# A decoder layer on one core: a router in passes of 12 and 4 token tiles, output products between projection chunks, and a rearranged first batch

## The chip, the core and the metric

The kernel runs on one core of a Trainium2 chip. The core has TensorE (PE) for matrix products, VectorE (DVE), ScalarE (ACT) and GpSimd (POOL) for elementwise work, SyncE (SP) as a further issuer of transfers, and 16 DMA engines. The metric is the device time in microseconds of one execution; lower is better. The kernel is written by hand engine by engine: each engine has its own list of instructions, runs it in order, and waits on semaphores for the others.

## What is computed

A decoder layer over x of 4 batches x 512 tokens x 512 features, cut to what matters:

```python
# 1: causal attention, 16 query heads, 4 key/value heads of 32, rotary embedding
xn = layernorm(x)
q, k = rope(xn @ wq + bq, xn @ wk + bk); v = xn @ wv + bv
x = x + softmax_causal(q k^T / sqrt(32)) v @ wo + bo
# 2: a sigmoid gate of a context (512 x 128 per batch) against the row
x = x + 0.6 * sigmoid(ctx@wi + (ctx@wj)^T + b) + 0.4 * layernorm(x)
# 3: mixture of 8 experts (the best 2 per token) and a shared expert
h = layernorm(x)
s = softmax(h @ gate^T); w, idx = top_k(s, 2), weights normalised
y = sum over the 2 experts e of w_e * (silu(h@w1e[:, :352]) * (h@w1e[:, 352:])) @ w2e
x = x + y + (silu(h@sw1.T) * (h@sw2.T)) @ sw3.T
```

Each float32 product is made of three float16 products: high x high, high x low and low x high.

## The kernel before

**Attention.** The four batches go through one loop body (`batch(b)` on each engine). PE first attends batch b (`attend`: 32 pairs of transposed scores, L1626; the exponentials on ACT, L890; masks on POOL, L682; products with the values, L1612). Then it makes batch b+1's projections (`project`, L1533: five chunks of 128 columns, 12 products each, in the order keys, then four chunks of queries; `project_values`, L1545), the context terms of batch b (`context`, L1562 and L1564), and then the four output products of batch b (`output`, L1656, 12 products for a tile of 128 tokens). Beside the output tiles it computes the first 20 of 48 rows of scores of batch b+1 (`row_scores`, L1589 and L1591; `LEAD` is 20), of which DVE takes the maxima (`row_maxima`, L1149). The list `BESIDE_OUT` says which rows follow which output tile: 0 to 4, 5 to 10, 11 to 13, 14 to 19.

**The exchange between projection and scores.** DVE rotates each chunk (`rotate`, L1115 to L1129, with a shuffle L1118 that frees the PSUM bank for the next chunk but one) and ACT copies the high half (L838). When the keys are ready SP issues 12 small transfers that stack them (`load_stacks`, L509), and when the first two query chunks are ready, 24 more (L515); the first 12 of these are needed by the first row of scores. After row 13 of the list, the negated maxima of the first group of heads are turned (L1579), copied by ACT (L878) and sent by SP into the stack (`load_negmax`, L521), and the first pair of transposed scores of `attend` waits for them.

**The residual.** SP loads x again (`load_xr`), POOL adds the output bias with an accumulating transfer (`add_bias`, L675), and DVE adds each output product to it (`add_output`, L1179), which waits for that transfer (`xrb_ok`).

**The first batch.** ACT scales the projection weights to their high half (L938, L939) ahead of the normalisation of x (L822); PE turns x (L1513) into PSUM banks 6 and 7 alternately, ACT takes the high half (L829) and DVE the low half (L1103). DVE makes the low half of the weights (L1344) and, after its 20 rows of maxima, that of the output weights (L1359), for which the first exponentials wait. POOL loads the first expert weights (L689) when the query stack is in.

**Expert weights.** The weights of shared and routed experts are loaded in float32 to `stage`. The first ones in halves of 2816 and 1536 columns: ACT makes the high half (L908) and scales the stage (L934), POOL subtracts (`low_part`, L696) and issues the next load. Two halves fall after each attention batch, the last two in the shared tiles 1 to 3. The last four experts come in 12 pieces (`load_piece` on SP, L556; `high_piece` on ACT, L928; `low_piece` on DVE, L1236): `EARLY_UNIT` and `LATE_UNIT` say at which shared tile, before or after the gate product, a piece is converted.

**Shared tiles, then routed tiles.** PE runs 16 shared tiles (iteration i: turn the activation of tile i-1, L1724; `up` of tile i, L1713; `down` of tile i-1, L1734), ACT copies the result of tile i-2 to one of four buffers (L1027) and POOL adds it to the output (`add_shared`, L749); for the copy of tile 7 and later, the buffer's earlier transfer must have landed, which is that of four tiles before. The 39 routed tiles follow in the same way with gathered rows.

**The router**, in two passes of 8 tiles: logits (PE, L1671), best two (`best_two`, DVE, L1244 to L1262, with 8 `MAX8` and 8 `FIND_INDEX8`), exponentials (`pair_exps`, ACT), weights (`weigh_pairs`), counts (PE, L1745, L1746), ranks (`rank_pairs`, one dependent addition a tile, L1294) and places (`place_pairs`, L1300 to L1307). Then POOL scatters the pairs' token numbers to DRAM: two indirect transfers a tile (`scatter`, L755), with an `add_shared` after each group of `SCATTERED`. When both passes' scatters have landed SP loads the tables of the routed tiles (`load_meta`, L562), and POOL gathers the rows (`gather`, L765). In the last attention batch, pass 0's `best_two` stands on DVE ahead of the output additions.

## Time and profile before

| | us |
|---|---|
| median of 3 runs (lowest, highest) | 800.91 (799.89, 804.48) |
| the profiled execution, its own time | 801.11 |
| its span in the profile | 799.3 |
| first batch, up to the first transposed scores | 0 to 67.57 |
| attention of batches 1, 2, 3 begins | 164.62, 260.07, 355.70 |
| shared tiles begin | 424.91 |
| routed tiles begin | 550.32 |
| last matrix product | 786.9 |

The profile counts us from the start of the span. Busy times are sums over an engine; `[idle before <-releaser]` in a timeline row is the time for which the engine stood still ahead of it and what ended that. `PEclk` is the granted clock of TensorE as a share of its full speed: 1.00 is 2.4 GHz and 0.50 is 1.2 GHz. SPq is SP's queue, where a row is the issuing of transfers, not their movement.

### The profile page before, as it was taken

Reading aid. Unit: us, or ns where it says so; the run is one execution under the profiler, and the core shown is the slowest. Engines: PE = TensorE matmul, PEld = TensorE weight load, DVE = VectorE, ACT = ScalarE, POOL = GpSimd, SP = SyncE. Lnnn points to the kernel's source line nnn. Section 1 sums busy time; section 2 is a strip of 40 time slices with the busy share of each in tenths; the row PEclk is TensorE's granted clock in tenths of the full one; section 3 lists DMA queues with packets and bytes.
Section 4 is the critical chain, followed back from the end, with each engine's and each line's share of the span. In section 5 each row is a group of like instructions: output and inputs, shape, how many; then the busy total and the mean of one; then the engine's idle time right before and its main releaser. Section 6 shows DMA issues by size and latency. Waiting matters only on the chain.

```text
span 799.3 us, 13847 instructions
## 1 busy us (share of the span) xinstructions
PE 675.0 (84%) x4632; PEld 357.9 (45%) x4633; DVE 442.1 (55%) x986; ACT 321.5 (40%) x490; POOL 320.3 (40%) x376
## 2 busy tenths in 40 slices
PE   1858998799877898777987699698999999999993
PEld 1323444344343333433344365354556666666561
DVE  4866848489887898875888857352111111111110
ACT  4113573255535674444656454352222222222221
POOL 2001441525405344052545618855444544545422
PEclk9966999899989999898989999999999999999997
DMA  7233034600545106348317579998989888899843
GB/s 244 71 84 145 2 107 99 178 2 3 177 104 154 55 15 148 84 138 204 76 41 191 171 189 84 152 187 157 165 122 138 131 128 147 120 139 136 124 60 40
DMA packets 110435, 94.15 MB, mean 118 GB/s; under 512 B 70768, under 2 KB 85104, under 8 KB 110384
## 3 DMA queue, kind: packets, MB, share of 16 engines
q1 hardware_dynamic: 93328, 51.24, 30.2%
q0 software_dynamic: 17056, 42.25, 27.7%
q8 instruction: 30, 0.49, 0.3%
q14 instruction: 21, 0.17, 0.1%
HBM read 43.31 MB, written 23.53 MB: 84 GB/s over the span
## 4 chain that ended last, share of the span: by engine, by line
PE 49%; DVE 23%; POOL 7%; issue 6%; DMA 5%; SPq 4%; ACT 4%; ACTq 0%; DVEq 0%; POOLq 0%
PE ps L1713 19%; PE ps L1734 10%; DVE W L1149 8%; PE ps L1656 5%; POOL metad L755 4%; PE ps L1612 4%; PE ps L1589 3%; PE ps L1626 2%; PE ps L1724 2%; SPq L515 2%; DVE arena L1118 2%; DVE arena L1127 1%; DVE arena L1115 1%; DMA W<-arena 1%; PE ps L1533 1%
## 5 line engine op out<-in xcount | busy, mean ns | idle before, releaser
L1713 PE MATMUL ps<-W,arena 128*128 (+1 forms) x1032 | 161.2, 313 | 5.0 <-issue 4.7
L1149 DVE TENSOR_REDUCE W<-ps 128x1 f32<-128x384 f32 (+3 forms) x176 | 106.6, 636 | 35.8 <-PE ps L1591 34.5
L1713 PEld LDWEIGHTS ps<-W,arena 128*128 128x128 f16 x1032 | 100.4, 97 | 56.4 <-issue 7.6
L1734 PE MATMUL ps<-W,arena 128*128 (+3 forms) x495 | 118.0, 383 | 7.7 <-DVE arena L1443 7.6
L682 POOL TENSOR_SCALAR_AFFINE_SELECT W<-W 128x256 f32<-128x256 f32 x128 | 54.0, 429 | 131.1 <-ACT W L890 129.9
L1438 DVE SCALAR_TENSOR_TENSOR arena<-ps,arena 128x352 f32<-128x352 f32 x55 | 28.8, 524 | 140.3 <-ACT arena L1016 135.4
L890 ACT ACTIVATE W<-ps 128x1024 f32<-128x1024 f32 (+3 forms) x128 | 83.1, 704 | 45.9 <-PE ps L1626 45.2
L1589 PE MATMUL ps<-arena,W 96*128 96x128 f16 (+3 forms) x256 | 70.2, 334 | 27.2 <-DVE W L1149 13.7
L1612 PE MATMUL ps<-W 128*32 128x128 f32 (+3 forms) x1024 | 82.7, 441 | 9.4 <-DVE arena L1163 5.6
L696 POOL TENSOR_TENSOR W<-stage,W 128x2816 f16<-128x2816 f32 (+1 forms) x10 | 43.5, 4350 | 86.1 <-ACT stage L934 86.0
L1443 DVE TENSOR_TENSOR arena<-ps,arena 128x384 f16<-128x384 f32 x55 | 30.6, 557 | 83.7 <-ACT arena L1009 83.6
L1016 ACT ACTIVATE arena<-ps 128x352 f32<-128x352 f32 x55 | 25.5, 464 | 124.9 <-PE ps L1713 124.9
L1734 PEld LDWEIGHTS ps<-W,arena 128*128 128x128 f16 (+1 forms) x495 | 48.0, 98 | 61.3 <-DVE arena L1443 7.9
L778 POOL DMA_INDIRECT out<-arena x39 | 61.9, 1587 | 19.9 <-DMA out<-arena 11.6
L1533 PE MATMUL ps<-W 128*128 128x512 f16 x240 | 56.3, 392 | 4.9 <-DVE arena L1118 3.8
L1009 ACT ACTIVATE arena<-ps 128x384 f16<-128x384 f32 x55 | 26.9, 488 | 80.9 <-PE ps L1724 80.4
L1626 PE MATMUL ps<-W,arena 98*128 98x512 f16 (+3 forms) x256 | 50.0, 313 | 7.7 <-DMA W<-arena 6.4
L1589 PEld LDWEIGHTS ps<-arena,W 96*128 96x128 f16 x256 | 23.4, 103 | 73.0 <-DVE W L1149 49.1
L765 POOL DMA_INDIRECT arena<-h16d,arena x39 | 41.2, 1057 | 25.1 <-issue 11.0
L1656 PE MATMUL ps<-W 128*128 128x512 f16 x192 | 49.2, 414 | 1.4 <-POOL W L670 1.4
L1713 PE MATMUL ps<-W 128*128 128x352 f16 x288 | 47.8, 325 | 1.0 <-DVE W L1179 1.0
L1591 PE MATMUL ps<-W 128*128 128x128 bf16 (+2 forms) x176 | 47.3, 269 | 0.0
(169 smaller groups left out, 896.0 us busy)
## 6 DMA issues: line engine op xcount, KB each, us to landing
stage<-in_w POOLq DMA_DIRECT2D x6, 1408.0 KB, 7.0
W<-W SPq DMA_DIRECT2D x96, 64.0 KB, 2.0
W<-in_x SPq DMA_DIRECT2D x5, 1024.0 KB, 5.7
stage<-in_w POOLq DMA_DIRECT2D x6, 768.0 KB, 6.3
out<-arena SPq DMA_DIRECT2D x17, 256.0 KB, 2.0
stage<-in_w SPq DMA_DIRECT2D x6, 704.0 KB, 8.2
out<-arena POOLq DMA_DIRECT2D x16, 256.0 KB, 7.6
arena<-in_x SPq DMA_DIRECT2D x3, 1024.0 KB, 5.8
```

The lines of the kernel that those rows point to most:

```text
L682: pool.affine_select(out=blk, in_=blk, compare_op=ALU.is_ge, fill=0.0, base=0, pattern=[[0, 2], [1, P]], channel_multiplier=-1).then_inc(m ...
L778: pool.indirect_dma_start(out[:, :], token_of(i), y_buffer(y_slot(j)), None, compute_op=ALU.add)\
L890: a.activation(pT[:, u % 4, :, 0:n], ps[:, 2 * (u % 2):2 * (u % 2) + 2, 0:n], ACT.Exp, scale=SC)\
L1149: v.tensor_reduce(m[:, g, t, h:h + n], ps[:, 7 - i % 2, 0:n * w].rearrange("p (h w) -> p h w", h=n), AX.X, ALU.max).then_inc(m_ok, 1)
L1533: ins = pe.matmul(ps[:, PROJ_BANK[k], :], wpart[:, kc, c * P:(c + 1) * P], xpart[:, kc, :], start=(n == 0), stop=(n == 3 * KC - 1))
L1589: pe.matmul(ps[:, bank, j * w:(j + 1) * w], Qst[0:96, REP * g + h + j, t * P:(t + 1) * P], Kst[0:96, g, 0:w], start=(j == 0), stop=False)
L1591: ins = pe.matmul(ps[:, bank, 0:n * w].rearrange("p (h w) -> p h w", h=n)[:, :, t * P:w], identb, mk.unsqueeze(1).to_broadcast([P, n, P]), ...
L1612: ins = pe.matmul(ps[r * DK:(r + 1) * DK, bank, P * j:T], left, pT[:, (2 * q + r // 2) % 4, r % 2, 0:n], start=(j == 0), stop=(j == NT - 1 ...
L1626: ins = pe.matmul(ps[:, 2 * (u % 2) + i, 0:T - P * j], Kst[0:98, c, P * j:P * (j + 1)], Qst[0:98, REP * c + 2 * r2 + i, P * j:T], start=Tr ...
L1656: ins = pe.matmul(ps[:, t, :], opart[:, c, t * P:(t + 1) * P], wpart[:, c, :], start=(n == 0), stop=(n == 3 * KC - 1))
L1713: ins = pe.matmul(ps[:, 1 + 2 * k + g, 0:FF], src[:, xpart + c, :], w_cols(off, part * W1N + c * 2 * FF + g * FF, FF), start=(n == 0), sto ...
L1734: ins = pe.matmul(ps[:, DN_BANK[k], :], left[0:r, k, c, :], w_cols(off, 2 * W1N + part * W2N + c * D, D, r), start=(n == 0), stop=(n == 8))
```

## The change

- **First batch.** DVE makes the high half of the projection weights (one scaling of 128 x 3072) after the statistics of x; ACT starts with the normalisation. PE turns the four tiles of x into four banks, so that none waits for another's copy. The low half of the weights comes in two parts. The stack transfers are shared between the queues of SP and ACT, 18 each. The low half of the output weights moves from DVE to POOL (ACT scales their stage in place for it), and POOL issues the first expert loads only when the first negated maxima have landed.
- **Outputs between chunks.** `output(b, 0)` and `output(b, 1)` stand behind the fourth and the fifth projection chunk of batch b+1, and the two additions on DVE behind `rotate` 3 and 4. After the context come output 2, the first third of output 3, rows 0 to 2, the second third, rows 3 to 5, the last third, and rows 6 to 19.
- **Router.** Passes of 12 and 4 tiles. `best_two(0)` moves from the last attention batch to shared tile 4, its exponentials likewise, `weigh_pairs(0)` to tile 5, `rank_pairs(0)` and `place_pairs(0)` to tile 6, ahead of the gate product. Pass 1 follows in tiles 8 and 9. POOL's wait for the stored rows (`st_out`) moves from ahead of the scatters to ahead of the gathers. Scatter groups: four of 3 tiles, then two of 2.
- **Pieces.** The last two of the 12 pieces (10 and 11) are issued by SP behind the wait for the scatters and behind four table loads each. Pieces 2 and 6 to 9 change places in the lists. POOL's subtractions are cut into 8 and 4 instructions.

```diff
-BESIDE_OUT = [range(0, 5), range(5, 11), range(11, 14), range(14, LEAD)]
+BESIDE_OUT = (range(0), range(0, 3), range(3, 6), range(6, LEAD))
...
-PARTS = ((0, 2 * NT), (2 * NT, TT))
-SCATTERED = (((0, 1), (2, 3), (4, 5), (6, 7)), ((8, 9), (10, 11, 12), (13, 14, 15)))
-EARLY_UNIT = {11: 6, 13: 9}
-LATE_UNIT = {5: 0, 6: 1, 7: 2, 8: 3, 9: 4, 10: 5, 11: 7, 12: 8, 13: 10, 14: 11}
+PARTS = ((0, 3 * NT), (3 * NT, TT))
+SCATTERED = (((0, 1, 2), (3, 4, 5), (6, 7, 8), (9, 10, 11)), ((12, 13), (14, 15)))
+EARLY_UNIT = {7: 2, 11: 7}
+LATE_UNIT = {5: 0, 6: 1, 7: 3, 8: 4, 9: 5, 10: 6, 11: 8, 12: 9, 13: 10, 14: 11}
+LOW_CUTS = (8, 4)
...
+        def load_keys(eng, c):
+            k_hi, k_lo = qk_hi[32 * c:32 * c + 32, 4, :], qk_lo[32 * c:32 * c + 32, 4, :]
+            for at, src in ((0, k_hi), (32, k_hi), (64, k_lo)):
+                eng.dma_start(Kst[at:at + 32, c, :], src).then_inc(kst_in, 16)
+        def load_queries(eng, g, r):
...
-                for c in range(KVH):
...
+                share = 2 if b == 0 else 1
+                for c in range(KVH // share):
+                    load_keys(sp, c)
                 for g in range(0, KVH, 2):
                     sp.wait_ge(rope_ok, 5 * b + g + 3)
...
+                    for r in range(REP // share):
+                        load_queries(sp, g, r)
...
-            for u in range(3, n_units):
+            for u in range(3, n_units - 2):
                 load_piece(u)
             sp.wait_ge(table_ok, 2)
             for part, (lo, hi) in enumerate(PARTS):
                 sp.wait_ge(sc_out[part], 32 * (hi - lo))
-            for i in range(META_SEMS):
-                load_meta(i)
+            for half in range(2):
+                for i in range(META_SEMS // 2):
+                    load_meta(half * (META_SEMS // 2) + i)
+                load_piece(n_units - 2 + half)
...
-                pool.tensor_tensor(w_cols(s * WN, dst + n, n), stage[:, o:o + n], w_cols(s * WN, dst, n),
-                                   ALU.subtract).then_inc(wlo_ok, 1)
+                for at in range(0, n, n // LOW_CUTS[h]):
+                    ins = pool.tensor_tensor(w_cols(s * WN, dst + n + at, n // LOW_CUTS[h]), ...
+                ins.then_inc(wlo_ok, 1)
...
+            pool.wait_ge(wo_hi_ok, 2)
+            pool.tensor_tensor(wo_lo, wo_stage, wo_hi, ALU.subtract).then_inc(wo_ok, 1)
+            pool.wait_ge(wqkv_ok, 2)
+            pool.wait_ge(nm_in, 32)
...
+            def first_rope():
+                for k in range(5):
+                    a.wait_ge(rot_ok, k + 1)
+                    a.activation(qk_hi[:, CHUNK[k], :], t1[:, k % 2, :], ACT.Copy).then_inc(rhi_ok, 1)
+                    if k == 1:
+                        a.wait_ge(rope_ok, 1)
+                        for c in range(KVH // 2, KVH):
+                            load_keys(a, c)
+                    if k >= 3:
+                        a.wait_ge(rope_ok, 2 * k - 3)
+                        for r in range(REP // 2, REP):
+                            load_queries(a, 2 * (k - 3), r)
...
+            v.wait_ge(wqkv_in, 48)
+            v.tensor_scalar(wqkv_hi.rearrange("p k n -> p (k n)"), stage[:, 0:KC * NQKV], WSCALE, None, ALU.mult)\
+                .then_inc(wqkv_hi_ok, 1)
...
# DVE, batch(b)
                     if has(b, 1):
                         rotate(b + 1, k)
+                        if k >= 3 and k < 5:
+                            add_output(b, k - 3)
...
# PE, project(b)
                     ins.then_inc(proj_ok, 1)
+                    if b >= 1 and k >= 3:
+                        for part in range(3):
+                            output(b - 1, k - 3, part)
...
# PE, shared tiles
                 up(0, i, i % 2, turned(i))
-                if i == 1:
+                if i == 5:
                     count_experts(0)
-                if i == 4:
+                if i == 3:
+                    logits(2 * NT, 3 * NT)
+                if i == 7:
                     pe.wait_ge(rank_ok, 1)
-                    logits(2 * NT, 3 * NT)
-                if i == 6:
                     logits(3 * NT, TT)
```

## Rows read from the trace of the kernel before

**Rows 1.** The page: shares of the chain that ended last.
```profile
PE 49%; DVE 23%; POOL 7%; issue 6%; DMA 5%; SPq 4%; ACT 4%; ACTq 0%; DVEq 0%; POOLq 0%
```

**Rows 2.** Windows: stretch, length, busy us of each engine (instructions), granted clock, DMA share, GB/s.
```profile
49.70:64.50 14.80, 13.06 (x52) 4.17 (x52) 11.30 (x21) 0.59 (x1) 1.83 (x2) 0.50 0.52 160
...
142.90:152.00 9.10, 7.88 (x31) 3.29 (x31) 4.15 (x8) 2.15 (x2) 8.78 (x3) 0.64 0.51 130
```

**Rows 3.** Timeline of all engines, first batch: start us, length us, engine, line, operation.
```profile
13.88 2.91 ACT L822 ACTIVATE W<-W 128x512 f32<-128x512 f32 x4
...
20.82 3.57 PE L1533 MATMUL ps<-W 128*128 128x512 f16 x8 [0.73 <-DVE W L1103]
...
31.69 8.73 SPq L509 DMA_DIRECT2D arena<-W  x12
...
40.47 15.37 SPq L515 DMA_DIRECT2D W<-W  x24
...
49.70 0.58 PE L1589 MATMUL ps<-arena,W 96*128 96x128 f16 x4 [7.29 <-DMA W<-W]
...
57.95 1.83 POOL L689 DMA_DIRECT2D stage<-in_w  x2 [41.07 <-DMA W<-W]
```

**Rows 4.** Chain that ended last, whole span: start us, length us, what; end of first batch.
```profile
61.81 5.63 DMA W<-arena
```

**Rows 5.** Timeline of PE, between batches 0 and 1.
```profile
126.68 2.76 PE L1533 MATMUL ps<-W 128*128 128x512 f16 x12 [0.50 <-DVE arena L1118]
...
133.21 1.51 PE L1545 MATMUL ps<-W 128*128 128x128 f16 x24 [1.75 <-DVE arena L1118]
...
142.92 0.59 PE L1589 MATMUL ps<-arena,W 96*128 96x128 f16 x4 [3.79 <-DMA W<-W]
...
158.36 0.39 PE L1579 MATMUL ps<-W 128*8 128x128 f16 x4 [0.61 <-DVE W L1149]
```

**Rows 6.** Timelines of DVE and POOL, same place: maxima, bias transfer, subtractions.
```profile
151.51 3.61 DVE L1149 TENSOR_REDUCE W<-ps 128x1 f32<-128x384 f32 x6
...
120.71 1.37 POOL L675 DMA_DIRECT2D arena<-W  x1
142.27 5.52 POOL L696 TENSOR_TENSOR W<-stage,W 128x2816 f16<-128x2816 f32 x1 [20.18 <-ACT stage L934]
...
148.89 3.11 POOL L696 TENSOR_TENSOR W<-stage,W 128x1536 f16<-128x1536 f32 x1
```

**Rows 7.** Timeline of DVE, shared tiles 0 to 3: small instructions that take long.
```profile
429.89 3.80 DVE L1076 TENSOR_SCALAR W<-W 128x4 int32<-128x4 int32 x1
...
449.68 2.98 DVE L1075 TENSOR_SCALAR W<-W 128x4 f32<-128x4 f32 x1
...
453.70 4.08 DVE L1082 SCALAR_TENSOR_TENSOR W<-W 128x4 f32<-128x4 f32 x1
...
459.65 1.57 DVE L1294 TENSOR_TENSOR W<-ps,W 128x8 f32<-128x8 f32 x8
```

**Rows 8.** Timeline of POOL, shared tiles: wait for stored rows, first and last scatter.
```profile
475.97 0.23 POOL L789 IOTA arena<- 128x16 int32 x2 [17.11 <-DMA h16d<-arena]
...
477.68 1.07 POOL L755 DMA_INDIRECT metad<-arena  x1 [0.31 <-issue]
...
527.91 0.96 POOL L755 DMA_INDIRECT metad<-arena  x1 [0.30 <-issue]
```

**Rows 9.** Timelines of ACT, SP and PE, shared tiles: piece 10, table loads, first routed tile.
```profile
532.85 1.38 ACT L928 ACTIVATE W<-stage 128x1408 f16<-128x1408 f32 x1 [0.27 <-DMA stage<-in_w]
...
535.96 8.12 SPq L562 DMA_DIRECT2D arena<-metad  x8
...
550.32 3.75 PE L1713 MATMUL ps<-W,arena 128*128 x24 [2.92 <-issue]
```

**Rows 10.** Line 556 (SP's piece loads), its answer: time from issue to landing.
```profile
DMA to landing us min/median/max: 4.6/8.2/21.9
```

**Rows 11.** The page, DMA issues: the bias transfer; count, size each, median us to landing.
```profile
arena<-W POOLq DMA_DIRECT2D x3, 1024.0 KB, 8.3
```

More of the change, by code:

```diff
@@ L1413, in batch @@
                     x3_post(b - 1)
-                if not has(b, 1):
-                    best_two(0)
-                for t in range(NT):
-                    add_output(b, t)
-                    if not has(b, 1) and t == 1:
-                        for k in range(NT):
-                            low_rows(b - 1, k)
-                    if has(b, 1):
-                        for i in BESIDE_OUT[t]:
-                            row_maxima(b + 1, i)
+                if has(b, 1):
+                    add_output(b, 2)
+                    for part in range(3):
+                        for i in BESIDE_OUT[part]:
+                            row_maxima(b + 1, i)
+                    add_output(b, 3)
+                    for i in BESIDE_OUT[3]:
+                        row_maxima(b + 1, i)
+                else:
+                    for t in range(NT):
+                        add_output(b, t)
+                        if t == 1:
+                            for k in range(NT):
+                                low_rows(b - 1, k)
             v.wait_ge(g_in, 16)
@@ L1536, in project @@
                     ins.then_inc(proj_ok, 1)
+                    if b >= 1 and k >= 3:
+                        for part in range(3):
+                            output(b - 1, k - 3, part)
             def project_values(b):
@@ L1645, in attend, with output @@
                 products(QUADS - 1)
-            def output(b, t):
-                if t == 0:
+            def output(b, t, part):
+                if t == 0 and part == 0:
                     pe.wait_ge(oTp_ok, KVH * b + KVH)
@@ L1695, in batch @@
                 context(b)
[L1696 to L1700 removed]
+                if has(b, 1):
+                    for part in range(3):
+                        output(b, 2, part)
+                    for part in range(3):
+                        for i in BESIDE_OUT[part]:
+                            row_scores(b + 1, i)
+                        output(b, 3, part)
+                    for i in BESIDE_OUT[3]:
+                        row_scores(b + 1, i)
+                else:
+                    for t in range(NT):
+                        for part in range(3):
+                            output(b, t, part)
             batches(pe, batch)
```

92 lines of the change are left out of this document (41 added, 51 removed).

## The prediction

> **What bounds the kernel now.** I read the chain of waits first, then windows by stage, then the timelines of the engines at the places that the diff touches. PE holds 49% of the chain and DVE 23%, POOL, the DMA and "issue" 18% together [rows 1]: PE is the bound inside long stretches, and what is to be had lies in the seams. There are three kinds of seam.
>
> First, the start. The first row of scores stands at 49.70, after 7.29 us in which PE waits for stacked queries; SP takes 8.73 us to issue 12 key transfers and 15.37 us for 24 query transfers [rows 3]. PE then runs at half clock to 64.5 [rows 2], and the transfer of the negated maxima takes 5.63 us, because the 2.2 MB of expert weights issued at 57.95 [rows 3] fly beside it [rows 4]. Second, the three gaps between attention batches, from the last projection to `attend`. PE waits 0.50 and 1.75 us for DVE inside the projections and 3.79 us for the stacks, then falls to a granted clock of 0.64 [rows 2, 5]. Third, shared tiles to routed tiles: small DVE instructions last 3 to 4 us beside POOL's subtractions [rows 6, 7]; POOL waits 17.11 us for the stored rows, scatters without a pause, SP reads the tables at 535.96, and PE waits 2.92 us at the first routed tile [rows 8, 9]. The 39 routed tiles behind it are PE's and stay as they are.
>
> **Part 1, the first batch.** ACT no longer scales weights before the normalisation. It began at 13.88 [rows 3], and the statistics were ready at 12.3; the four-bank turns let it run through, so the projection begins near 17.6 instead of 20.82 [rows 3], 3 us earlier. DVE's new scaling of 128 x 3072 costs 3 us at most (no more than the 3.35 us of the two-input instruction on the same tile) and lies where DVE waited. The stacks: with 6 + 12 transfers on either queue, keys take 6 x 0.73 = 4.4 us, and the first 12 queries 6 x 0.64 = 3.8 us instead of 7.7. On ACT the key issues hold the copy of chunk 2 by about 1.5 us, and DVE with it by 0.8 us. First row at 44.5 if the queues do not disturb each other, at 47 if they share one issuer; I take 45.7, 4 us earlier. Behind it the 20 rows still run at half clock, 14.8 us [rows 2]. The maxima's transfer now has no expert load beside it: 2.5 us instead of 5.63, which takes 3 us off. Sum: **-7 us** (-4 to -9). The output weights' low half on POOL is done before the first exponentials, since POOL needs 2048 columns at the 1.9 ns that rows 6 give ((5.52 - 3.11) / 1280), 4 us, from about 52.
>
> **Part 2, outputs between chunks.** Nothing is removed from PE: 48 products move, 12 a tile, 2.76 us like a chunk's 12 [rows 5]. Between batches 0 and 1, output 0 follows the fourth chunk and fills the 0.50 us, output 1 follows the fifth and fills most of the 1.75 us; the context ends near 139 instead of 136.4. Output 2 and a third of output 3 then end at 142.5, just ahead of the stacks at 142.92 [rows 5], which SP's 24 issues set and which do not move. So of the 28.3 us from 136.4 to 164.6, rows and two thirds of one output remain behind 142.9. There DVE is the bound: 6 maxima in 3.61 us [rows 6], 20 rows about 12 us, with the remaining addition, the first row and a few bubbles 14.5 us: PE is done at 157. But then the transfer of the maxima, issued near 154, is late next: row 13 came at 158.36 and moves to about 154, and POOL's expert loads, at 148 and 152 now, move back to 150 and 155 by the cuts and fly beside it. At the contended 5.6 us [rows 4] it lands at 160, alone at 157.5. I take 159.6: **-5 us**. Between batches 1 and 2 and 2 and 3 the stacks were no wait (the first rows followed output 0 at once), the rows start 0.8 us earlier and everything from there is 17 us instead of 20.4: **-3.7 us** each (-2 to -5). Cover: `add_output` 0 waits for the bias transfer issued at 120.71 [rows 6], which takes 8.3 us to land [rows 11], 129 to 130.4; DVE asks at 131.9. If that cover is gone, DVE's rotation, queries and values queue behind it, and each us late is a us lost. Sum of three gaps: **-12.4 us** (-5 to -17).
>
> **Part 3, cutting POOL's subtractions.** A DVE instruction that meets one waits to its end: 3.80, 2.98 and 4.08 us instead of 0.17 [rows 7], 10.4 us of stall. A cut of 352 columns takes 0.2 + 352 x 0.0019 = 0.87 us and the whole 7.0 instead of 5.52 us. The statistics are a chain of some 14 dependent small instructions, and each can meet the next cut; while 8 cuts run, about 8 of them get through. So the end of the chain moves little: -1.5 us, bounds 0 and -9 (all stalls gone, less what PE has beside them).
>
> What the row shows is a wait for a whole instruction; the Trainium skill, SBUF — State Buffer, section "Who interferes with whom", says the same of the port pair that DVE and GpSimd share, an exclusive lock for the length of the instruction, and that two SBUF inputs on DVE suffice against a POOL instruction that reads SBUF. By that rule every link of this chain can wait once for each cut, which speaks against a large gain; were only the first link caught, the sum would be 7 us lower.
>
> **Part 4, the router.** The scatters began at 477.68, held by the store and not by the router, whose first pass was placed at 470.5. Now pass 0 takes 12 tiles and starts a tile later: `best_two` after gate 4 (4.4 us for 12 tiles; 3.45 us for 8), weights in tile 5, ranks (12 x 0.197, from 1.57 us for 8 [rows 7]) and places in tile 6, 4 us. Tile 6's part began near 475.7; with the exponentials' table loads on ACT (+1.1) and part 3 (-1.5) it ends near 481. The scatters thus begin **3.5 us later**, not earlier. POOL's list is the same 32 scatters, one addition fewer ahead of the last: 50 us from first to last [rows 8]. Landed 7 us later: SP goes on at 538 instead of 535.96.
>
> What is late next is new. Piece 10 was issued at about 525 and converted at 533 in tile 13, with 0.27 us of waiting [rows 9]. Now SP issues it behind the scatters and four tables at 1.0 us [rows 9]: 542.3, and it lands by 549 to 551 (8.2 us [rows 10]). ACT waits for it in tile 13, and behind it are queued its copies for tiles 13, 14 and 15, the gates and the results; DVE and PE wait for these. From the landing: high part 1.4, low part 1.6, copy and low activation 0.6, down 13, up 15 and its gate, piece 11 (issued 4.5 us after piece 10), down 14: 11 us. The first routed tile starts at 560.8 instead of 550.32 [rows 9]: **+10.5 us** (+6 with both loads at 4.6 us, +15). The 2.92 us of waiting for the gathered rows are inside this.
>
> **Sum.** 801.1 (span 799.3 + 1.8 around it) - 7 - 12.4 + 10.5 = 792.2; that execution stands 0.2 us above the median 800.91, so 792 us.
>
> **Rivals.**
> - *ACT is not held by piece 10*: if the shared tiles, which wait for their buffers' transfers, come so late that piece 10 is there, only the later scatters remain: 801.1 - 19.4 + 1 = 782.7. For it: PE already waits in tiles 9 to 12. Against: tile 13 was at 531, 18 us ahead of the landing.
> - *The gaps are bound by transfers as before*: maxima beside the expert loads hold `attend` and the queues of SP and ACT share one issuer: -1.5 for each gap, -3 for the start, +10.5: 804. Rows 4 speak for the first, nothing shown for the second.
> - *Slower*: pieces 10 and 11 land in 21.9 us as the slowest did [rows 10], beside gathers and additions. From a landing over 17 us (8.2 + 9) the kernel is slower than before; at 21.9: 792 + 14 = 806. Against: 21.9 was seen beside scatters, which are over then.
> - *The cuts free DVE*: several links pass between two cuts, tiles 1 to 4 are 7 us earlier, and the scatters too: 785. For it: POOL's fixed 0.2 us an instruction; against: the links are dependent and 0.2 us apart.
>
> A rule of the Trainium skill bears on the start: DMA: Bandwidth & Descriptors, "Issuing engines are not separate DMA queues", says that issuing from several engines saves only the sequencer's time. Here that time is what rows 3 show as the wait; by the rule the halves go at full speed and the first row stands at 44.5, and with one shared issuer at 47; no row of this trace has transfers of ACT.
>
> **How the numbers follow.** Forecast 0.45, with its own range 787 to 798; piece 10 no wait 0.20; gaps bound 0.13; slow landings 0.12; cuts 0.10. Within 0.5% is 796.9 to 804.9, about what a measurement here can tell from no change. Faster: 0.45 x 0.93 + 0.20 + 0.10 = 0.72; same: 0.03 + 0.13 = 0.16; slower 0.12. A range of 781 to 804 leaves out the slow landings and some of the ends, under 2 in 10.
>
> **What would show it.** The first transposed scores at 60.5 (was 67.57), `attend` 1 at 152.6, 2 at 244.5, 3 at 336.7, up 0 near 406; a window between the batches at full clock; no wait of DVE at `add_output` 0. Then scatters from 462, the first table load at 519, ACT waiting some 15 us for piece 10, the first routed tile at 542. Wrong, if ACT shows no such wait, if the scatters begin before 458, or if `attend` waits for the maxima as long as it saved.

## The result, and the profile after

The changed kernel takes 801.29 us (median of 20 runs, 796.51 to 805.73); the kernel before, measured beside it, takes 805.06 us (20 runs, 798.35 to 811.68). The ratio is 0.9956, interval [0.9935, 0.9978]: faster by 0.44%, about 3.5 us, where 1.1% was forecast. Single executions scatter by some 4 us: the profiled one of the changed kernel took 802.71 us, that of before 801.11. So I compare positions inside the profiles to see where time went, and ratios to see how much.

The page of the changed kernel, its head and the shares of the chain that ended last, against [rows 1]:

```profile
span 800.9 us, 13893 instructions
...
PE 48%; DVE 21%; SPq 7%; POOL 7%; issue 5%; DMA 5%; ACT 5%; ACTq 1%; POOLq 0%; DVEq 0%
```

The timeline of all engines in the first batch, changed kernel, against [rows 3, 4]:

```profile
12.14 2.93 ACT L841 ACTIVATE W<-W 128x512 f32<-128x512 f32 x4 [10.04 <-DVE W L1130]
...
17.53 15.09 PE L1573 MATMUL ps<-W 128*128 128x512 f16 x60 [0.78 <-DVE W L1136]
...
27.17 3.81 SPq L497 DMA_DIRECT2D arena<-W  x6
28.52 4.05 ACTq L497 DMA_DIRECT2D arena<-W  x6
...
35.40 3.93 ACTq L503 DMA_DIRECT2D W<-W  x6
...
41.23 0.38 PE L1632 MATMUL ps<-arena,W 96*128 96x128 f16 x4 [2.99 <-DVE W L1169]
...
48.85 4.05 POOL L723 TENSOR_TENSOR W<-W 128x2048 f16<-128x2048 f32 x1 [32.08 <-ACT W L978]
49.72 3.21 DVE L1188 TENSOR_SCALAR W<-W 128x16 f16<-128x16 f32 x1
...
58.24 1.92 PE L1669 MATMUL ps<-W,arena 98*128 98x512 f16 x4
```

The projection starts 3.3 us earlier, and the first row of scores stands at 41.23, 8.5 us earlier; what it waits for is now DVE's values, not the stacks, since ACT and SP each issue six transfers in 3.8 to 4.1 us side by side. ACT's issuing still has a share in that wait: its six query issues end at 39.33, only then does it copy the last chunk, and DVE waits 1.41 us for this copy ahead of the values. At the first transposed scores the lead is 9.3 us (58.24 against 67.57). The last line but one is the first sign of what follows: a 128x16 instruction that takes 0.17 us when alone lasts 3.21 us, to the end of POOL's new subtraction of the output weights (48.85 + 4.05 = 52.90).

Then the batches. Windows over the whole core, cut at the first transposed scores of a batch and at the first projection of the next: attention, gap, attention, gap, attention, gap. Kernel before (columns as in rows 2), then the changed one:

```profile
67.57:115.51 47.94, 44.12 (x413) 20.04 (x413) 29.80 (x68) 30.45 (x50) 19.52 (x38) 0.93 0.12 32
115.51:164.62 49.11, 39.00 (x222) 18.39 (x219) 33.11 (x62) 13.41 (x13) 14.48 (x8) 0.93 0.50 132
164.62:210.72 46.10, 41.53 (x414) 18.94 (x413) 39.82 (x87) 32.77 (x54) 20.35 (x38) 1.00 0.12 40
210.72:259.44 48.72, 39.59 (x223) 19.52 (x220) 39.55 (x84) 18.30 (x21) 14.46 (x8) 0.93 0.54 143
259.44:306.65 47.21, 41.94 (x414) 18.78 (x413) 41.55 (x91) 32.88 (x54) 20.92 (x38) 1.00 0.20 67
306.65:355.70 49.05, 39.58 (x223) 19.73 (x220) 39.91 (x84) 18.30 (x21) 15.49 (x15) 0.93 0.45 115
```

```profile
58.24:106.47 48.23, 44.43 (x414) 20.10 (x413) 30.87 (x71) 30.43 (x50) 21.32 (x40) 0.92 0.25 81
106.47:152.14 45.67, 37.46 (x222) 17.95 (x219) 36.69 (x63) 13.40 (x13) 15.88 (x18) 0.91 0.54 141
152.14:201.58 49.44, 45.71 (x413) 20.02 (x413) 38.54 (x86) 32.75 (x54) 20.89 (x38) 0.91 0.13 43
201.58:248.15 46.57, 37.67 (x223) 17.96 (x220) 42.00 (x85) 17.15 (x19) 15.84 (x18) 0.91 0.55 143
248.15:297.37 49.22, 45.51 (x413) 20.06 (x413) 40.89 (x90) 33.79 (x57) 21.82 (x38) 0.91 0.19 65
297.37:343.51 46.14, 37.55 (x222) 17.94 (x219) 41.65 (x84) 16.72 (x19) 16.87 (x25) 0.91 0.48 121
```

The gaps shrink by 3.4, 2.2 and 2.9 us, 8.5 together. But attention 1 goes from 46.10 to 49.44 and attention 2 from 47.21 to 49.22, with the same 413 products, and their granted clock from 1.00 to 0.91: with 0.3 in attention 0, 5.6 us are given back. The next lines show what happens ahead of the first of these attentions, from the timeline of the changed kernel and from its windows at the start of attention 1:

```profile
135.13 6.52 POOL L712 TENSOR_TENSOR W<-stage,W 128x352 f16<-128x352 f32 x8 [22.08 <-ACT stage L967]
...
142.75 3.51 POOL L712 TENSOR_TENSOR W<-stage,W 128x384 f16<-128x384 f32 x4
143.01 3.30 DVE L1188 TENSOR_SCALAR W<-W 128x16 f16<-128x16 f32 x1
...
147.17 0.59 PE L1622 MATMUL ps<-W 128*8 128x128 f16 x4 [3.64 <-DVE W L1182]
```

```profile
144.00:160.00 16.00, 11.72 (x47) 4.30 (x51) 10.77 (x17) 4.04 (x5) 4.64 (x8) 0.51 0.40 137
160.00:164.00 4.00, 4.00 (x37) 1.64 (x33) 1.43 (x3) 1.67 (x3) 0.47 (x2) 0.85 0.00 1
```

Row 13's small instruction (the high half of the negated maxima, L1188) now begins 0.26 us after POOL's second subtraction and is released at its end (143.01 + 3.30 = 146.31; POOL ends at 146.26). PE idles 3.64 us behind it, and then works at half clock through the rest of the rows and the first 8 us of attention. In the second and third gap L1188 lasts 3.76 and 3.84 us.

The collision itself is not new there. In the kernel before, the same instruction (L1155) took 0.17 us in the first gap, but 1.90 and 2.24 us in the other two:

```profile
249.81 1.90 DVE L1155 TENSOR_SCALAR W<-W 128x16 f16<-128x16 f32 x1
```

PE had 12 output products of 2.75 us to do beside it, and waited 0.77 and 1.11 us ahead of the turned maxima. With the outputs moved forward PE has nothing left for this place, and waits 4.10 and 4.18 us.

Last, the shared tiles, timelines of DVE, POOL, SP, ACT and PE, against [rows 7 to 9]:

```profile
417.33 4.27 DVE L1110 TENSOR_SCALAR W<-W 128x4 f32<-128x4 f32 x1
...
443.24 3.71 DVE L1114 TENSOR_TENSOR W<-W 128x4 f32<-128x4 f32 x1
...
469.37 1.08 POOL L774 DMA_INDIRECT metad<-arena  x1 [12.42 <-DVE arena L1340]
...
527.55 4.10 SPq L575 DMA_DIRECT2D arena<-metad  x4
531.70 0.43 SPq L569 DMA_DIRECT2D stage<-in_w  x1
...
536.01 1.38 ACT L961 ACTIVATE W<-stage 128x1408 f16<-128x1408 f32 x1 [11.03 <-DMA stage<-in_w]
543.99 1.49 ACT L961 ACTIVATE W<-stage 128x1536 f16<-128x1536 f32 x1 [5.38 <-DMA stage<-in_w]
...
497.65 0.90 PE L1774 MATMUL ps<-ident,arena 128*128 128x128 f32 x3 [9.29 <-DVE arena L1477]
...
539.56 4.02 PE L1784 MATMUL ps<-W,arena 128*128 128x512 f16 x9 [9.85 <-DVE arena L1482]
...
550.46 1.81 PE L1763 MATMUL ps<-W,arena 128*128 x11 [0.21 <-issue]
```

The shared tiles start at 412.15, 12.8 us earlier than before, and the first routed tile at 550.46, 0.1 later: the stage is 138.3 us long instead of 125.4. Two waits make most of it: piece 10 and piece 11 on ACT (11.03 and 5.38), which PE meets as 9.85 us ahead of the `down` product of tile 13, and PE's 9.29 us, instead of 4.34, ahead of turning the activation of tile 9: ACT waits there for an output buffer, and the additions that free the buffers now stand behind six scatters each.

### The profile page after: what moved, and what is told of

Same layout as the page of the kernel before. It is cut to its first block, busy times and chain, and to the rows that moved or that the text cites. A ratio compares the mean times of both kernels' runs of the same rounds, so it can differ in the third digit from the quotient of the medians.

```text
span 800.9 us, 13893 instructions
## 1 busy us (share of the span) xinstructions
PE 680.4 (85%) x4632; PEld 357.7 (45%) x4633; DVE 451.0 (56%) x987; ACT 322.0 (40%) x491; POOL 336.4 (42%) x427
## 4 chain that ended last, share of the span: by engine, by line
PE 48%; DVE 21%; SPq 7%; POOL 7%; issue 5%; DMA 5%; ACT 5%; ACTq 1%; POOLq 0%; DVEq 0%
PE ps L1763 19%; PE ps L1784 10%; DVE W L1182 7%; PE ps L1655 5%; POOL metad L774 5%; SPq L497 3%; PE ps L1632 3%; PE ps L1669 3%; SPq L503 3%; PE ps L1698 2%; DVE W L1188 2%; PE ps L1774 2%; PE ps L1573 2%; DMA W<-arena 1%; ACT W L841 1%
## 5 line engine op out<-in xcount | busy, mean ns | idle before, releaser
L1784 PE MATMUL ps<-W,arena 128*128 (+3 forms) x495 | 120.0, 388 | 14.6 <-DVE arena L1482 14.6
L1655 PE MATMUL ps<-W 128*32 128x128 f32 (+3 forms) x1024 | 85.8, 454 | 10.4 <-DVE arena L1196 6.1
L1632 PE MATMUL ps<-arena,W 96*128 96x128 f16 (+3 forms) x256 | 74.5, 353 | 18.0 <-DVE W L1182 9.8
L712 POOL TENSOR_TENSOR W<-stage,W 128x352 f16<-128x352 f32 (+1 forms) x60 | 50.5, 890 | 84.7 <-ACT stage L967 84.6
L1573 PE MATMUL ps<-W 128*128 128x512 f16 x240 | 55.4, 389 | 1.9 <-DVE arena L1151 1.1
L1669 PE MATMUL ps<-W,arena 98*128 98x512 f16 (+3 forms) x256 | 53.1, 328 | 3.8 <-DMA W<-arena 3.0
L1634 PE MATMUL ps<-W 128*128 128x128 bf16 (+2 forms) x176 | 49.7, 282 | 0.0
L1655 PEld LDWEIGHTS ps<-W 128*32 128x32 f32 x1024 | 27.6, 111 | 47.2 <-issue 26.7
```

Source lines behind the costliest of these rows:

```text
L712: ins = pool.tensor_tensor(w_cols(s * WN, dst + n + at, n // LOW_CUTS[h]), stage[:, o + at:o + at + n // LOW_CUTS[h]], w_cols(s * WN, dst ...
L1573: ins = pe.matmul(ps[:, PROJ_BANK[k], :], wpart[:, kc, c * P:(c + 1) * P], xpart[:, kc, :], start=(n == 0), stop=(n == 3 * KC - 1))
L1632: pe.matmul(ps[:, bank, j * w:(j + 1) * w], Qst[0:96, REP * g + h + j, t * P:(t + 1) * P], Kst[0:96, g, 0:w], start=(j == 0), stop=False)
L1634: ins = pe.matmul(ps[:, bank, 0:n * w].rearrange("p (h w) -> p h w", h=n)[:, :, t * P:w], identb, mk.unsqueeze(1).to_broadcast([P, n, P]), ...
L1655: ins = pe.matmul(ps[r * DK:(r + 1) * DK, bank, P * j:T], left, pT[:, (2 * q + r // 2) % 4, r % 2, 0:n], start=(j == 0), stop=(j == NT - 1 ...
L1669: ins = pe.matmul(ps[:, 2 * (u % 2) + i, 0:T - P * j], Kst[0:98, c, P * j:P * (j + 1)], Qst[0:98, REP * c + 2 * r2 + i, P * j:T], start=Tr ...
```

## The experiments

All were compared with the kernel before on the same chip; ratios are to that kernel, with their intervals. On this scale 0.001 is 0.8 us. In what follows "gap" and "attention" are the stretches of the windows above.

### The parts alone

Each run applies to the kernel before only the lines of the diff that belong to one part.

**First batch alone.** Edit: the split keys and queries, the split projection weights, four-bank turns, the output weights' low half on POOL.

> The kernel before with the new first batch alone (split halves of the QKV weights, both queues for the stacks, output weights' low part on POOL). My theory, from the two profiles: the first batch ends 9.1 us earlier and nothing later takes it back, so this is 8 to 10 us faster than before (ratio about 0.989). Rival: the early start is given back at the half clock or at POOL's later first weight load, so under 4 us remain.

Ratio 0.9849 [0.9808, 0.9889], 12 us, 9 at the least. Attention 0 begins at 57.8. The start is kept, though PE now waits 10.07 us at the first routed tile.

**Output order alone.** Edit:

```diff
-BESIDE_OUT = [range(0, 5), range(5, 11), range(11, 14), range(14, LEAD)]
+BESIDE_OUT = (range(0), range(0, 3), range(3, 6), range(6, LEAD))
...
+                    if b >= 1 and k >= 3:
+                        for part in range(3):
+                            output(b - 1, k - 3, part)
```

> The kernel before with the new order of output products and rows alone, subtractions uncut. Collision theory: row 13's small VectorE instruction falls under POOL's second subtraction and waits its full 3.1 us in each of the three gaps, PE idles behind it, its clock falls, and attend 1 and 2 start at the lower clock; each gap gains 3 us, the attends give back 3 each: 3 to 5 us faster in all. Rival (the longer attends of the changed kernel have another cause, such as the earlier first batch or the cuts): attend stays at 46 to 48 us and this is 8 to 10 us faster.

Ratio 0.9914 [0.9881, 0.9947], 7 us. Gaps 44.8, 45.2, 45.8; attentions 1 and 2 48.9 and 49.0. So the longer attentions come with the output order, without the cuts and without the new first batch, as expected; the gain of 7 us is more than the expected 3 to 5, whose upper end lies inside the interval. L1155, row 13's instruction here, lasts 1.43, 2.65 and 2.74 us: shorter than the 3.1 I expected, as it began inside the subtraction, and, but for the first, not far above the 1.90 and 2.24 us of the kernel before.

**Router alone.** Edit: `PARTS`, `SCATTERED` and the unit lists as in the change, with its places for `best_two`, ranks and places, and `load_piece` behind the tables.

> The kernel before with the new router passes alone. Theory (ScalarE waits for piece 10, which stands behind the table): shared stage 138 us against 125, and the kernel 10 to 14 us slower than before. Rival: the stage lengthened in the changed kernel because the batches ahead of it left transfers or the clock in another state, so alone it costs under 6 us.

Ratio 1.0101 [1.0054, 1.0148]: 8 us slower, between the two expectations; the interval reaches into both. The stage (first shared tile to first routed tile) is 137.0 us.

**Without the router.**

> The changed kernel with the router passes of before (8 and 8 tiles); first batch, output order and cuts stay. Theory: the router's 12 us come off what the changed kernel takes: 12 to 16 us faster than before (ratio 0.980 to 0.985). Rival (the parts do not add up, the last stage is bound by a transfer that takes back what came early): 4 to 8 us faster, no better than the changed kernel by more than 3.

Ratio 0.9844 [0.9796, 0.9892], against 0.9956: the router costs 9 us inside the change. The stage is 129.0 us, not 125.4, so something else in the change lengthens it too. The cuts (below) may be a part of it, but not all: a version further down that has the old router and no cuts has 129.9. PE waits 10.37 us at the first routed tile here, 2.92 us before, so part of an earlier start is waited there. What sets that time was not tested.

**Cuts alone.** Edit: `LOW_CUTS = (8, 4)` and its loop in the kernel before.

> The kernel before with POOL's subtractions cut into 8 and 4, nothing else. Theory after the uncut version of the changed kernel was 6 us faster: a short VectorE instruction is released only at the end of a cut or of all four, so the cuts bring nothing, and they keep POOL 1.0 and 0.4 us longer at each pair and in the shared stage: 2 to 6 us slower than before. Rival (cuts cost only together with the new router or output order): within 1.5 us of before.

Ratio 1.0045 [1.0005, 1.0085]: 3.6 us slower; stage 127.8. The four parts sum to -12.2 - 6.9 + 8.1 + 3.6 = -7.4 us with an uncertainty of some 6; the change gave -3.5.

### Taking out one cost at a time

**Cuts out of the change.**

```diff
-LOW_CUTS = (8, 4)
+LOW_CUTS = (1, 1)
```

> The changed kernel with POOL's two subtractions uncut. Theory from the profile (the 4 cuts hold a VectorE instruction as long as the one did; the 8 cuts let one pass per 0.8 us, and cost 1.4 us more on POOL): gaps within 0.5 us of 46, the wait of gated(3) kind within 1 us, whole time within 2 us of the changed kernel. Rival (the cuts carry part of the gain, as the forecast's 1.5 with its bound of 9 allowed): 4 to 9 us slower, in the shared stage above all.

Ratio 0.9883 [0.9843, 0.9923], against 0.9956 [0.9935, 0.9978]: 6 us faster. My expectation of "within 2 us" was wrong, and the rival, which had the uncut version slower, was wrong by its sign: the cuts cost. The timeline of this kernel, same place as above:

```profile
141.84 3.11 POOL L712 TENSOR_TENSOR W<-stage,W 128x1536 f16<-128x1536 f32 x1
...
142.97 2.02 DVE L1188 TENSOR_SCALAR W<-W 128x16 f16<-128x16 f32 x1
```

The uncut first subtraction is 1.0 us shorter and the second 0.4, so the small instruction, which comes at the same time as with the cuts, is released at 144.99 instead of 146.31. The gaps are 1.5, 0.8 and 0.6 us shorter, the stage 133.1 instead of 138.3.

**Which cuts.** `(8, 1)`, and `(1, 4)`.

> The changed kernel with 8 cuts in POOL's first subtraction and the second whole. If the 6 us of the cuts come of POOL's extra time in the first (1.0 us a pair, which pushes the second later onto row 13's instruction), this stays at the changed kernel's time within 2 us and L1188 waits 3.0 us in place of 3.3. If they come of the second one's cuts, it is 4 to 6 us faster, like the uncut run.

> The changed kernel with the first subtraction whole and 4 cuts in the second. If the first one's cuts cost: 3 to 5 us faster than the changed kernel, L1188's wait in the gap 2.4 us in place of 3.3. If the second one's cost: same as the changed kernel within 2 us.

Ratios 0.9944 [0.9904, 0.9984] and 0.9911 [0.9876, 0.9945]. L1188 in the first gap lasts 3.00 and 2.41 us. The intervals of the two overlap, but the gaps (45.9, 46.2, 45.9 against 44.5, 45.4, 45.5) say that there it is the 8 cuts of the first subtraction that cost: they shift the second one onto the small instruction. This holds for the gaps alone. The stage is 137.4 and 139.1 us in these two, as long as with both cuts, against 133.1 with none; which cuts lengthen the stage, one profile of each does not tell.

**POOL's second subtraction held** until row 13's values are formed:

```diff
-                for h in range(2):
-                    low_part(b, h)
+                low_part(b, 0)
+                if has(b, 1):
+                    pool.wait_ge(nmc_ok, KVH * b + KVH + 1)
+                low_part(b, 1)
```

> The changed kernel, but POOL begins its second subtraction of a gap only when the negated maxima of the next batch's first head pair are formed, so row 13's small instruction cannot meet it. Collision theory: L1188's 3.3 to 3.9 us fall to 0.2, the three gaps shrink from 46 to 43 us, and if the lower clock came of that wait, attend 1 and 2 fall from 49.4 to 46.5 us: 10 to 15 us less in the profile up to output 3. Rival A (the clock falls for another reason): only the gaps shrink, 8 to 10 us. Rival B (the maxima's transfer or the weights bind anyway, as my forecast had it): under 3 us.

Ratio 0.9805 [0.9767, 0.9844]: 12 us faster than the change. Timeline, then the windows of attentions 1 and 2:

```profile
142.29 0.21 DVE L1190 TENSOR_SCALAR W<-W 128x16 f16<-128x16 f32 x1
...
142.80 3.51 POOL L712 TENSOR_TENSOR W<-stage,W 128x384 f16<-128x384 f32 x4 [0.28 <-DVE W L1192]
...
144.50 3.43 DVE L1184 TENSOR_REDUCE W<-ps 128x2 f32<-128x512 f32 x6 [0.60 <-PE ps L1636]
```

```profile
148.86:198.03 49.17, 45.44 (x413) 20.07 (x413) 38.13 (x85) 32.77 (x54) 20.94 (x38) 0.91 0.17 57
...
241.28:290.31 49.03, 45.30 (x412) 19.96 (x413) 40.46 (x89) 32.86 (x55) 21.87 (x38) 0.92 0.23 80
```

The collision is gone (0.21 us), also the part of it that the kernel before had, and the subtraction now lies beside six maxima that read PSUM and are not held by it. The gaps are 42.6, 43.3 and 43.3, 3 us shorter each. The attentions stay at 49 with 0.91: rival A. So the wait costs its own 3 us, and the clock in attention hangs on something else. PE now waits 1.66 us for the maxima's transfer, which takes 3.62 us: the wait that I had forecast is the next one behind. The rows from 142 to 146 us ran at a granted clock of 1.00; it fell at about 147, and from the start of attention 1 it was

```profile
148.86:157.00 8.14, 7.88 (x30) 3.10 (x34) 3.66 (x7) 3.45 (x4) 1.62 (x4) 0.50 0.24 90
```

**Filler products on PE at row 13.** 14 products that nobody reads, meant to fill the wait.

```diff
                 if k == NU:
+                    if b >= 1 and g == 0:
+                        pe.wait_ge(x2_ok, NT * (b - 1) + 1)
+                        for n in range(14):
+                            pe.matmul(ps[:, 0, :], wqkv_hi[:, n % KC, 0:P], xhi[:, n % KC, :], start=True, stop=True)
```

> The changed kernel with 14 products of 128x512 that nobody reads on TensorE ahead of row 13's wait in batches 1 to 3 (about 3.3 us at the full clock). It takes nothing of the wait, but TensorE is busy through it. If the idle stretch behind row 13 lowers the clock: gaps stay at 46 to 46.5 us, the granted clock of the rows and of the first 10 us of attend 1 and 2 stays at 1.00, and attend 1 and 2 are 46 to 47 us instead of 49.4: 5 to 7 us less. Rival (the clock falls from the thin work around it, or for the DMA wait behind it): attends stay at 49 us and the kernel is the same or 1 us slower.

They do not fill it. Row 13 starts with a wait for the maxima of row 11, which DVE takes behind L1188, and the filler stands behind that wait in PE's order:

```profile
146.85 5.05 PE L1623 MATMUL ps<-W 128*128 128x512 f16 x14 [3.67 <-DVE W L1182]
```

PE idles as long as before (3.67, 3.92 and 4.38 us in the three gaps), and the filler comes on top. Ratio 1.0012 [0.998, 1.0044], 4 to 5 us slower than the change. But the windows of attentions 1 and 2:

```profile
155.44:200.94 45.50, 41.52 (x413) 18.95 (x413) 38.74 (x87) 32.75 (x54) 20.86 (x38) 1.00 0.14 47
...
251.08:298.17 47.09, 41.88 (x412) 18.79 (x413) 41.15 (x91) 34.92 (x59) 21.67 (x38) 1.00 0.20 68
```

Attention is at 1.00 and 45.5 and 47.1 us long, as before the change, while the gaps are 49.3, 50.1 and 51.0: the 14 products took 5 us, mostly at half clock. This ties the length of attention to its clock at the start, and shows no gain from this filler. It also shows the full clock in attention although the 3.7 to 4.4 us of waiting are all there. What an uninterrupted PE would have done in that wait was not tested.

**Pieces 10 and 11 ahead of the table**, as in the kernel before:

```diff
-            for u in range(3, n_units - 2):
+            for u in range(3, n_units):
...
-                load_piece(n_units - 2 + half)
```

> The changed kernel with the last two pieces of weights issued ahead of the wait for the table's scatters, as in the kernel before. Theory (ScalarE in tile 13 waits for piece 10, issued behind four table loads): ScalarE's 11.0 and 5.4 us at L961 and TensorE's 9.9 us ahead of the last product of the shared stage go, the first routed tile starts 6 to 10 us earlier (relative to the shared stage's start: 138.3 to 129 to 132), 6 to 10 us faster than the changed kernel. Rival (the table's loads or the gathers end last anyway): under 3 us.

Ratio 0.9867 [0.9832, 0.9902]: 7 us faster than the change; stage 130.8. ACT no longer waits for the last pieces, and PE's wait of 9.85 us is gone; it waits instead at the first routed tile, for the gathered rows:

```profile
543.97 1.35 PE L1761 MATMUL ps<-W,arena 128*128 x4 [6.27 <-issue]
```

**The same, with an addition after every 4 scatters** in the first pass.

> The changed kernel with the last two pieces ahead of the table, and with an output add after every 4 scatters in place of every 6 in the first pass. If tile 9's wait for its output buffer (9.3 us on TensorE, 4.3 before) is a cost of its own, this is 3 to 5 us faster than the run with the pieces ahead alone, and the shared stage is 126 us in place of 130.8. If the time is only waited elsewhere (VectorE's pieces are the chain of this stage), within 1.5 us of it.

Ratio 0.9912 [0.9878, 0.9947], no better than without. The wait at tile 9 fell from 7.41 to 2.50 us, and the one at the first routed tile rose:

```profile
544.59 0.77 PE L1761 MATMUL ps<-W,arena 128*128 x2 [15.01 <-issue]
```

With the pieces out of the way, scatters, tables and gathers end last, and a wait taken away ahead of them is waited there.

### Putting the good parts together

**First batch, output order and hold; no cuts, router of before.**

> First batch and output order of the change, POOL's second subtraction held until row 13's values are formed, subtractions uncut, router passes of before. If the parts add (first batch 9, output order 7, hold 9 to 10, no cuts, router as before), this is 24 to 28 us faster than before (ratio 0.965 to 0.970). If instead the later start of POOL's second weight load or the gathers bind at the end, 14 to 18 us (ratio 0.978 to 0.983).

Ratio 0.9696 [0.9645, 0.9746], 783.0 us: the parts add. **The changed kernel with all three costs mended** (pieces ahead, hold, no cuts, new router):

> The changed kernel with its three costs mended: pieces 10 and 11 ahead of the table, second subtraction held, subtractions uncut; the router's 12 and 4 tiles stay. Theory: 801 - 7 (pieces) - 10 (hold) - 5 (cuts) = 779 to 783 us on the scale of 805 for before (ratio 0.968 to 0.973), 1 to 3 us behind the version with the router of before. Rival (the passes of 12 and 4 gain once the pieces are ahead): level with it or faster.

Ratio 0.9705 [0.9652, 0.9759], 785.0 us, level with it: passes of 12 and 4 tiles bring nothing over 8 and 8 once their cost is gone.

**The last tile's output products spread** over the rows, first with everything else as in the first of these two, then in the changed kernel alone:

```diff
-BESIDE_OUT = (range(0), range(0, 3), range(3, 6), range(6, LEAD))
+BESIDE_OUT = (range(0), range(0, 7), range(7, 13), range(13, LEAD))
```

> As the run with first batch, output order and hold, but the three parts of the last token tile's output products stand after rows 0, 7 and 13 in place of 0, 3 and 6. Theory (the granted clock falls in the thin work of rows 10 to 19 and in the wait for the maxima, and attend 1 and 2 begin at the lower clock): denser work keeps 1.00 longer, attends 49 to 47 us, 2 to 5 us faster than that run. Rival (products only move from idle to idle, or the wait for the maxima's transfer alone lowers the clock): attends stay at 49, same within 1 us or slower, since the last output lands later.

> The changed kernel with the three parts of the last tile's output products after rows 0, 7 and 13, all else as in the change (no hold, 8 and 4 cuts). Theory: the third part stands in PE's order ahead of row 13's wait, so TensorE works through 1.0 us of that wait and the row scores run at 1.00; where the clock is back ahead of attend, attend is 46 to 47 us: 3 to 6 us faster than the changed kernel, gaps within 1 us of 46. Rival (the spread helps only where row 13's wait is gone): within 2 us of the changed kernel, attends 49.

With the hold the ratio is 0.9607 [0.9558, 0.9655], 775.0 us, the lowest of this study (its interval just touches that of the version without the spread); in the change alone 0.9963 [0.9933, 0.9994], nothing, with attentions of 49.3, both. In the profile of the fast one, attentions 1 and 2 are:

```profile
147.29:192.79 45.50, 41.52 (x412) 18.93 (x413) 38.74 (x87) 32.75 (x54) 20.86 (x38) 1.00 0.19 64
...
236.14:285.65 49.51, 45.78 (x412) 20.07 (x412) 40.46 (x89) 33.04 (x55) 21.80 (x38) 0.91 0.21 76
```

Attention 1 began without a wait of PE; attention 2, which did not get shorter, after 2.01 us of waiting for the maxima's transfer. **Filler behind the last row**, where that wait is, 8 products of the same kind, in both versions:

> The version with first batch, output order and hold, plus 8 products of 128x512 that nobody reads on TensorE behind the last row scores of batches 1 to 3, where TensorE waits for the maxima's transfer (0.3 to 0.9 us in that version; the filler is 1.8 us at the full clock). If that wait starts the half clock, the attends fall from 49.3 to 46 and this is 5 us faster. Rival (the clock has fallen in the thin rows before it, windows 145 to 150 at 0.51): attends stay at 49, the filler costs 1 to 2 us a gap, 3 to 6 us slower.

> The same filler in the version with the spread outputs, whose attend 1 began at the full clock without a wait (45.5 us) and whose attend 2 (49.6 us) and the last one began after waits of 2.0 and 1.4 us. If the wait behind the last row decides there: attend 2 falls to 46 to 47, the clock of its first 10 us is 1.00, and the whole is 1 to 5 us faster than the spread version. Rival: attend 2 stays at 49 and the whole is 0 to 4 us slower.

Ratios 0.9655 [0.9605, 0.9704] and 0.9607 [0.9539, 0.9675]. In both profiles attentions 1 and 2 are 45.5 and 47.4, at 1.00. Windows of the first of the two, the end of gap 0 and attention 1:

```profile
145.00:150.00 5.00, 4.64 (x16) 1.74 (x17) 2.71 (x5) 0.00 (x0) 1.41 (x2) 0.66 0.69 257
150.00:155.00 5.00, 4.49 (x36) 2.14 (x37) 3.47 (x7) 3.45 (x4) 1.62 (x4) 1.00 0.03 11
```

The clock fell to 0.66 here too, and was back before attention began. The filler costs 1 to 2 us in a gap (44.4, 43.4, 44.6 against 42.6, 42.4, 42.4), and gives 4 and 2 in the attention behind it. In the spread version the gaps grew by 7.4 us in sum (43.6, 47.0, 44.1 against 41.7, 43.3, 42.3) and the attentions shrank by 2.1, with the ratio unchanged. That the first filler gains 3 us is likely, not shown: its interval overlaps that of the version without.

## Why the prediction was wrong, point by point

The direction was right, and the size was not: 9 us forecast, 3.5 measured. That 801.29 lies inside the range of 781 to 804 says little, as that range also holds 800.91, no change. By its steps:

- **Part 1, -7 us: the total near, its two terms not.** 9.3 us in the profile, 12 [9, 15] alone. I had 4 us for the first row and 3 us for the maxima's transfer. The first row came 8.5 us earlier, since the two queues did not disturb each other, and behind it only 0.9 us were gained: the transfer was free of the expert load, but row 13's instruction stood beside POOL's subtraction of the output weights for 3.21 us, which I did not see. That the errors nearly cancel is luck.
- **Part 2, -12.4 us: the step that failed first.** The gaps gave 8.5 us: 3.4 where 5 was forecast, then 2.2 and 2.9 where 3.7 each was. (Attention 1 was forecast at 152.6 and begins at 152.14, but only because the first batch ended 2.3 us sooner than forecast; attentions 2 and 3 were forecast at 244.5 and 336.7 and begin at 248.15 and 343.51.) For the first gap I named the maxima's transfer as late next, and for the others put the stretch behind the first row at 17 us instead of 20.4. What came late next was row 13's small DVE instruction under POOL's second subtraction: taking it out alone gave 3 us a gap. I had the rows for it: [rows 7] showed such instructions held for 3 to 4 us, and I priced them in the shared tiles only. My own times, POOL's loads at 150 and 155 and row 13 at 154, put it under the subtraction between them; in the other two gaps it was under it already, with PE's output products as cover, and these I moved away. The second failed term is a silent one: that attention keeps its length. It grew by 5.6 us at a lower clock, where the forecast had looked for a full clock between the batches. Both together: 8.5 - 5.6 = 3 us instead of 12.4 in these stretches. The cover of `add_output` 0 held: DVE did not wait for the bias transfer.
- **Part 3, -1.5 us, bounds 0 and -9: wrong sign.** (The term stands in the sum only inside part 4, as an earlier end of the router's first pass.) The cuts cost 3.6 us alone and 6 in the change. The bound at zero had no reason behind it: I had worked out 1.5 us more on POOL and given it no reader. It has one in the gaps: whatever is held to the end of the second subtraction. Nor did small instructions pass between the four cuts: L1188, L1110 and L1114 lasted 3.30, 4.27 and 3.71 us beside cuts of 0.88.
- **Part 4, +10.5 us: mechanism right, size near.** The router costs 8 [4, 12] alone and 9 in the change, and 7 of these are the two pieces behind the table, as said. ACT's first wait was 11.03 us for the forecast 15; from the end of this wait to the first routed tile it took 14.5 us, where I had 11. The scatters began 57.2 us into the stage, where I had said 56. Not forecast: the wait at tile 9.
- **Rivals.** None is what happened. "Gaps bound by transfers" is near in time (804) and wrong in cause, as the hold shows; "the cuts free DVE" was excluded by the cuts alone; "not held by piece 10" by the pieces ahead.

Sum with what the profiles show: first batch -9.3, gaps -8.5, attentions +5.6 (together -12.2 at the start of attention 3), the rest to the shared tiles -0.6, the stage +12.9, routed tiles and tail +1.5: +1.6 us in the span (799.3 to 800.9). The last term is not of the change: the stretch from the first routed tile to the end took 246.7 to 254.8 us over these kernels, which all do the same there. What makes that scatter I leave open.

The rule that I weighed for part 3, the Trainium skill, SBUF — State Buffer, "Who interferes with whom", also lists `tensor_scalar` among the operations that can take the port pair shared with GpSimd, and says that `tensor_reduce` on trn2 never contends. The traces here agree: the TENSOR_SCALAR of 128x16 lasted 3.30 us beside the subtraction, and six TENSOR_REDUCE beside it 3.43 us in all, 0.57 each. I had read only its clause on two inputs. The Trainium skill, DMA: Bandwidth & Descriptors, "Issuing engines are not separate DMA queues", says that issuing from several engines saves the sequencer's time; the first batch agrees, with six transfers each in 3.81 and 4.05 us side by side, 5.4 us from first to last, where one queue took 8.73 us for twelve [rows 3].

## What to carry to other kernels

When a change moves a chain earlier, list every small instruction on it that was seen to be held beside a long one of another engine, and look at what runs there at the new time, and at what covers its wait; one such instruction gave back as much as the reordering had won in a gap, and one wait of POOL for it was worth 12 us. Cutting the long instruction did not help what waited for its end, as the pieces followed back to back, and its added length moved what came behind. A filler has to be looked up in the new trace: one meant for a wait ran behind it. And when idle time is moved, check the stretch behind it: attention with the same products was 2 to 4 us longer when it began at the lower clock.

## What the runs showed of the hardware that I had not expected

- Four POOL cuts of 0.88 us back to back held one DVE instruction through all four (3.30 us), and its release came 0.05 us after the end of the last. Beside the run of eight, in the shared tiles of the changed kernel, a chain of small instructions passed one link per cut (timeline of DVE; alone each takes 0.16 or 0.17 us). Why the one group lets links through and the other does not is open; in these three cases the group of four follows POOL's issue of a transfer. The instruction at 417.33 was held already in such an issue (417.21 to 418.02), 0.71 us before the first cut.

```profile
439.03 0.78 DVE L1110 TENSOR_SCALAR W<-W 128x4 f32<-128x4 f32 x1
439.84 0.78 DVE L1111 TENSOR_SCALAR W<-W 128x4 int32<-128x4 int32 x1
```

- The granted clock of a stretch carries over: in the changed kernel TensorE, at 0.50 in the last rows, works at half speed for the first 8 us of attention 1 though it is busy there, and so it does with the hold. Attentions 1 and 2 fall into two groups over all kernels here: 45.5 to 47.4 us at 1.00, in every kernel with the old output order or a filler, and 48.3 to 49.8 us at 0.90 to 0.93, in every one with the new order and no filler, but for attention 1 of the spread version with the hold. Removing a 3 us wait did not change the group. Products that nobody reads did: 14 behind that wait in two of two attentions, 8 behind the last row in three of three; the fourth, attention 1 of the spread version, was at 1.00 without them. What in the rows and the waits around them lowers the clock is not settled.
